# Padding behind each expert's rows written one batch earlier, in blocks of 640 rows instead of 128

### Which function is being tuned?

```
x = x + 0.5 * ffn(layernorm(x))        # x: 8 batches x 512 tokens x 128
x = x + rwkv6_mixer(layernorm(x))
x = x + 0.5 * ffn(layernorm(x))

def ffn(x):
    x = x + attention(layernorm(x))    # 16 heads of 8, softmax over 512 tokens
    h = layernorm(x)
    e = argmax(h @ gate_w + gate_b)    # one of 8 experts for each token
    return x + w2[e] @ gelu(w1[e] @ h)
```

### What was edited?

Padding is written as 640 rows per expert (5 rows for each of 128 partitions, 5,140 bytes together) when batch 6 is counted, all by SyncE. Batch 7's rows, at most 512 for one expert, are then scattered over the front of it, so GpSimd waits for the eight padding writes before batch 7's scatter. ScalarE's writes and both final waits go away.

```
@@ mixer_phase @@
+        PAD = TPB + 1
@@ SyncE, after the loads of the last batch @@
+                sp.wait_ge(pads_ready, 1)
+                for e in range(E):
+                    row = sp.value_load(pad_row[0:1, e:e + 1], min_val=0, max_val=E * (TOK + P) - PAD * P)
+                    sp.dma_start(xs[ds(row, PAD * P), :].rearrange("(p n) c -> p n c", n=PAD),
+                                 s["padding"][:, 0:PAD, :]).then_inc(padded, 16)
                 if load is not None:
                     load[2](sp)
-
-                sp.wait_ge(pads_ready, 1)
-                for e in range(E // 2):
-                    row = sp.value_load(pad_row[0:1, e:e + 1], min_val=0, max_val=E * (TOK + P) - P)
-                    sp.dma_start(xs[ds(row, P), :], s["padding"][:, 0, :]).then_inc(padded, 16)
-                sp.wait_ge(padded, 16 * (E // 2))
@@ GpSimd, scatter(p) @@
                     pool.wait_ge(placed, p + 1)
+                    if p == B - 1:
+                        pool.wait_ge(padded, 16 * E)
@@ ScalarE, at its end @@
-                act.wait_ge(pads_ready, 1)
-                for e in range(E // 2, E):
-                    row = act.value_load(pad_row[0:1, e:e + 1], min_val=0, max_val=E * (TOK + P) - P)
-                    act.dma_start(xs[ds(row, P), :], s["padding"][:, 0, :]).then_inc(act_padded, 16)
-                act.wait_ge(act_padded, 16 * (E - E // 2))
@@ VectorE @@
                         if b == B - 1 and (g, u) == (3, 3):
                             places(b - 1)
+                            vec.wait_ge(ranks_read, b)
+                            v.tensor_copy(pad_row[:], run[b % 2][:]).then_inc(pads_ready, 1)
...
                 counted = run[SL % 2]
                 vec.wait_ge(ranks_read, SL)
                 vec.wait_ge(halved, SL)
-                v.tensor_copy(pad_row[:], counted[:]).then_inc(pads_ready, 1)
```

More of the change, by code:

```diff
@@ L376, in mixer_phase @@
         ranked, ranks_read, placed, pads_ready = sem("ranked"), sem("ranks_read"), sem("placed"), sem("pads_ready")
-        scattered, padded, act_padded = sem("scattered"), sem("padded"), sem("act_padded")
+        scattered, padded = sem("scattered"), sem("padded")
+        PAD = TPB + 1
         vector_step = sem("vector_step")
```

### What does the profiler show before the change?

One profiled execution on the slowest core, in us unless ns is written; L12 is line 12 of the kernel. 1 busy time (PEld: TensorE's weight loads), 2 busy tenths in 40 slices (PEclk: granted clock), 3 DMA queues, 4 the chain that ended last, 5 costly groups with the idle time before them and its releaser, 6 DMA issues. The chain is left out here.

```text
span 1456.9 us, 35636 instructions
## 1 busy us (share of the span) xinstructions
PE 1232.6 (85%) x12512; PEld 662.6 (45%) x12513; DVE 1033.9 (71%) x1826; ACT 860.6 (59%) x1742; POOL 573.1 (39%) x877
## 2 busy tenths in 40 slices
PE   4899999999995596398888754899999999995597
PEld 2344444444443596144455442334444444443597
DVE  5888898898983132378788755888998998983132
ACT  2588778787784353444334411588778787783353
POOL 6222323332222365355676536222323332222365
PEclk8699999999997798599999955699999999997799
DMA  7033553233110332100000005031233133201332
GB/s 233 27 103 101 160 158 111 62 120 103 60 32 29 86 97 61 47 2 3 3 2 2 3 1 174 23 101 64 95 107 109 51 118 103 61 32 33 77 95 57
DMA packets 78720, 105.95 MB, mean 73 GB/s; under 512 B 12409, under 2 KB 41692, under 8 KB 78576
## 3 DMA queue, kind: packets, MB, share of 16 engines
q1 hardware_dynamic: 71792, 90.31, 20.2%
q0 software_dynamic: 5632, 12.63, 2.6%
q10 hardware_dynamic: 1152, 1.05, 0.3%
HBM read 53.57 MB, written 50.38 MB: 71 GB/s over the span
## 5 line engine op out<-in xcount | busy, mean ns | idle before, releaser
L1004 DVE TENSOR_REDUCE maxima<-ps 128x2 f32<-128x1024 f32 x512 | 616.1, 1221 | 86.1 <-PE ps L665 84.8
L946 ACT ACTIVATE probs<-ps 128x512 f32<-128x512 f32 x1024 | 550.9, 600 | 121.9 <-PE ps L673 111.5
L665 PE MATMUL ps<-k_stack,q_stack 62*128 62x512 f32 x1024 | 390.7, 474 | 35.5 <-DVE maxima L1004 22.1
L673 PE MATMUL ps<-q_stack,k_stack 64*128 64x512 f32 x1024 | 397.0, 464 | 4.1 <-ACT q_whole L882 3.4
L683 PE MATMUL ps<-probs,v_stack 128*32 128x256 f32 x4096 | 330.3, 395 | 1.0 <-ACT probs L946 0.4
L665 PEld LDWEIGHTS ps<-k_stack,q_stack 62*128 62x128 f32 x1024 | 160.2, 194 | 233.1 <-issue 136.2
L673 PEld LDWEIGHTS ps<-q_stack,k_stack 64*128 64x128 f32 x1024 | 159.3, 187 | 30.6 <-ACT q_whole L882 8.6
L683 PEld LDWEIGHTS ps<-probs,v_stack 128*32 128x32 f32 x4096 | 81.6, 108 | 167.2 <-issue 149.2
L544 POOL CAST neg_wide<-maxima 128x16 fp32r<-128x16 f32 x64 | 12.6, 196 | 283.0 <-DVE maxima L1004 283.0
L1297 DVE COPY w_now<-w 128x512 f32 x80 | 34.3, 429 | 85.0 <-issue 49.8
L1278 ACT ACTIVATE xT<-ps,ln_b,ln_w 128x128 f32<-128x128 f32 x80 | 36.6, 457 | 89.6 <-PE ps L1249 89.6
(11 more groups left out here) (208 smaller groups left out, 1696.0 us busy)
## 6 DMA issues: line engine op xcount, KB each, us to landing
q_split<-q_parts SPq DMA_DIRECT2D x32, 512.0 KB, 3.6
k_split<-k_parts SPq DMA_DIRECT2D x32, 512.0 KB, 5.3
q_stack<-q_split SPq DMA_DIRECT2D x128, 128.0 KB, 2.6
k_stack<-k_split SPq DMA_DIRECT2D x128, 128.0 KB, 2.6
xt<-sorted SPq DMA_DIRECT2D x80, 128.5 KB, 2.1
w<-in_L_ffn_w SPq DMA_DIRECT2D x16, 256.0 KB, 3.2
rows<-in_L_attn_x SPq DMA_DIRECT2D x8, 256.0 KB, 4.1
q_stack<-max_rows SPq DMA_DIRECT2D x128, 8.0 KB
```

Source lines behind the costliest of these rows:

```text
L665: mm = t.matmul(psS[:, h, :], qs[g][score_rows(h), h // 2, u * P:(u + 1) * P], ks[g][score_rows(h), h // 2, :], start=True, stop=True)
L673: t.matmul(ring("e", G, u, n), ks[G % NG][half(h), h // 2, u * P:(u + 1) * P], qs[G % NG][half(h), h // 2, :], start=True, stop=True).then ...
L946: a.activation(probs[u % 2][:, h, :], ring("e", G, u, n), ACT.Exp, scale=float(DK) ** -0.5).then_inc(e_read, 1)
L1004: v.tensor_reduce(maxima[G % 2][:, :, pair, u:u + 1], psS[:, 2 * pair:2 * pair + 2, :], AX_X, ALU.max, negate=True).then_inc(s_read, 1)
```

### How long did it take before?

| what | us |
|---|---|
| time, median of 3 runs (1453.61 to 1456.59) | 1455.57 |
| the profiled execution's own time | 1458.89 |
| its span in the profile | 1456.9 |
| first ffn: slots of batch 6 known / padding rows' addresses known | 452.35 / 469.95 |
| first ffn: last scatter issued / first tile load issued | 475.52 / 485.79 |
| second ffn: last scatter issued / first tile load issued | 1349.20 / 1360.93 |

### Faster or slower?

The edit hardly moved the run time (-0.33%).

| | before | after |
|---|---|---|
| time, median of 12 runs each, us | 1453.96 | 1449.28 |
| lowest to highest, us | 1450.88 to 1457.57 | 1445.4 to 1452.43 |
| profiled execution / its span, us | 1458.89 / 1456.9 | 1452.43 / 1450.4 |

The ratio is 0.9967, 95% interval 0.9955 to 0.9979: 4.8 us faster, between 3.1 and 6.5.

What follows compares the result with a forecast made beforehand. Both mixer phase ends were taken as bound by the last DMAs, then the barrier. Per phase 3.7 - 0.5 = 3.2 us, 6.4 us for both: 1455.6 - 6.4 = 1449.2 us, range 1444 to 1461.

Steps and rivals of the forecast that it cites:

- the saving: At both mixer phase ends: gap from last scatter to first tile load shrinks from 10.3 towards 6 us; 6.4 us net.
- SyncE's wait for the padding's landing: At the mixer phase's end before the change: SyncE waits 5.7 us, until about 481.4 us, holding up the next phase.
- the delay: Before batch 7's scatter, which newly waits for the padding to land between 469 and 474 us: likeliest 0.5 us per phase.
- the clearing of the mixer's semaphores: At the mixer phase's end: keeps some of the gap, so the gain is counted as 3.5 to 4 us per phase.
- large packets at 400 to 414 GB/s: Early padding writes: large packets move at this rate, smaller at 240 to 300; 5.8 MB take 14.3 us at 406 GB/s.
- SyncE's issue: Early padding from about 453.6 us: SyncE needs about 1.2 us per issue, so the last is issued near 463.
- The other side: Padding at 240 GB/s lands near 479, scatter 8 us late, each phase loses 4 us, about 1464 us; slower by over 0.2%: 0.22.

### Why was the prediction right, and where its mechanism was not?

**The outcome.** 1449.2 us was predicted and 1449.28 measured, a closeness that is luck in part. The kernel before was taken as 1455.6 us from three runs, and the twelve runs give 1453.96; the saving was put at 6.4 us, and 4.8 were timed (3.1 to 6.5). The two errors of 1.6 us cancel. The main cause of the gain: before the change, 1.05 MB of padding was written beside GpSimd's last scatter, which landed 5.6 and 7.0 us behind its last issue (first and second ffn); with the padding out of its way it lands in 1.5 and 2.7 us. GpSimd's wait for this scatter and its drain of 2.69 us behind it are the last thing in the phase. The run that put the late padding back lost the whole gain (ratio 1.0009, 1.0000 to 1.0018); the run that put back the same writes and waits with an eighth of the bytes kept it (0.9958, 0.9941 to 0.9975).

**The step that failed: which wait ends last.** The prediction said that SyncE's wait for the padding's landing, over at 481.4 us, sets the end. It took the longest wait that the view of SyncE's waits shows, 5.7 us, for the one that ends the phase. The next row of the same view, 2.5 us waited at the barrier, speaks against it: an engine that still waits at the barrier was not the last. GpSimd was: its scatter had landed at 481.1, and its drain lasted until 484.0, against 7 ns for SyncE's. With all late padding on SyncE, SyncE's wait ended 1.0 us later from the cast than before and the load went out 1.2 us sooner (second ffn: 1.8 later, 1.4 sooner; time ratio 0.9982, 0.9972 to 0.9991), which a wait of SyncE that set the end before the change would forbid. The padding was in the way as traffic, not as something waited for. A wait of SyncE can become the last: in that run's second ffn it was over 1.3 us behind GpSimd's drain.

**Why the number came out all the same.** The saving was sized from gaps, 10.3 us between the last scatter and the next load against 5.95 us at the end of the expert phase, where scatters alone are outstanding. These gaps hold whatever ends last. 3.7 us per phase was said before the delay; in the traces the time from the last issue to the load fell by 4.0 us in the first ffn (10.3 to 6.2) and by 4.4 in the second (11.7 to 7.4). With the delay below, the load came 3.2 and 3.5 us nearer to the cast where 3.2 was said, so the saving and the delay were both sized too small, and these errors too nearly cancel. What is left of the gap was put down partly to the clearing of the mixer's semaphores; the trace shows 2.69 us of GpSimd's drain in it and 0.4 us for the clearing.

**The new wait.** The padding was to land between 469 and 474 us and hold the scatter back by 0.5 us. Its last bytes moved between 470 and 471 us, inside that range. The scatter started at 471.54, 0.87 us later from the cast than before (0.77 in the second ffn). A run with 2,432 padding rows instead of 5,120 took the wait away and brought the load 0.7 and 1.0 us nearer to the cast. The delay was mis-sized by 0.3 to 0.4 us. The step behind it, large packets at 400 to 414 GB/s, was read off other transfers at the kernel's start, and held for the padding: 373 to 427 in most slices. SyncE's issue took 11.84 / 8 = 1.5 us each instead of 1.2; no cost of it shows, as the rate stayed at 373 GB/s or more in all but one slice from 455 to 469 us.

**The other side.** The prediction's strongest way to a slower kernel was padding written at 240 GB/s, a scatter 8 us late, and 1464 us. It is a real danger, larger than said, but its condition was not met: the change writes 5 neighbouring rows for each partition, packets of 5,140 bytes. With the same rows written as packets of 1,028 bytes, mostly 187 to 315 GB/s, the scatter waited until 480.41, 9.3 us later from the cast than in the changed kernel (11.1 in the second ffn), and the kernel took 1470.56 us, ratio 1.0087 (1.0070 to 1.0105).

**How the scatter and the padding share.** In windows of 16 us that hold the whole scatter, its packets took 14.8 to 17.0% of the engines' time beside two queues of padding (four windows, of the kernel before and of the one with the late padding put back), 12.0 and 13.2% beside one, and 9.2% without padding. The Trainium skill, page "DMA: Bandwidth & Descriptors", section "Queues, rings and completion order", says that each DMA engine goes round the queues it has work for, one packet of several descriptors at a time. By that rule a scatter beside two padding queues gets a third of the turns, beside one a half, and alone all. This case's trace agrees in order; but with one queue the padding was also issued more slowly, over 8.7 us instead of 4.7, and no run separates the two. The same page's section "Issuing engines are not separate DMA queues" says that issuing from several engines saves only issue time. Here issuing all of it from SyncE was even 0.18% faster than the split over SyncE and ScalarE.

### What carries over to other kernels?

At a phase's end, ask of every engine when it reached the barrier, and look at its drain too: the one that still waits there is not the cause. Traffic that nobody waits for can still slow the transfer beside it, so take it out of the window of the transfer that is waited for last. If data must be written ahead of time in bulk, give each partition neighbouring rows: the same bytes took 17.9 or 28.5 us to be ready here, by the shape of the access pattern alone.

### What did the runs show of the hardware that was not expected?

- GpSimd's drain at the end of a block with indirect DMAs took 2.68 to 2.69 us at all fourteen mixer ends that were traced, and 3.3 us at the end of the first expert phase in all seven traces, even though it had already waited for its DMAs to land, 1.5 or 7.0 us behind the last issue alike. SyncE's took 7 ns behind its own wait (123 ns in the second mixer of the changed kernel). No run took the indirect DMAs out of the block, so what the drain waits for is open.
- Two queues writing 1.05 MB beside a scatter of 0.53 MB made its packets take 1.6 to 1.8 times as long (14.8 to 17.0% against 9.2% of the engines' time).
- GpSimd's drain hid 2.5 us of SyncE's lateness: with all late padding on SyncE, GpSimd was through at 479.0 us and SyncE at 481.5, but GpSimd's drain ran until 481.8. In the second ffn SyncE was 4.2 us behind GpSimd, and the drain hid only 2.9 of them.
